# Three of seven indicators on VectorE, two-operation angles, and a new order of the linear layers

**Profile.** One profiled execution on the slowest core, in us unless ns is written; L12 is line 12 of the kernel. 1 busy time (PEld: TensorE's weight loads), 2 busy tenths in 40 slices (PEclk: granted clock), 3 DMA queues, 4 the chain that ended last, 5 costly groups with the idle time before them and its releaser, 6 DMA issues.

```text
span 1217.2 us, 22271 instructions
## 1 busy us (share of the span) xinstructions
PE 1179.8 (97%) x6848; PEld 1034.2 (85%) x6848; DVE 968.9 (80%) x2011; ACT 830.0 (68%) x2257; POOL 583.2 (48%) x667
## 2 busy tenths in 40 slices
PE   6887899999999999999999999999999999999997
PEld 4776788888888888888888888888888888888885
DVE  6775478888888888888888888888888888888885
ACT  4324677777777777777777777777777777776772
POOL 5998344444445444445444445444454444453330
PEclk9998999999999999999999999999999999999998
DMA  8577798733333323333334433334333233333310
GB/s 308 186 218 236 226 284 270 237 83 101 109 107 94 101 82 108 109 101 100 95 86 109 109 97 103 85 97 109 107 94 104 80 106 109 102 88 91 83 53 27
DMA packets 209721, 151.87 MB, mean 125 GB/s; under 512 B 139834, under 2 KB 179003, under 8 KB 207555
## 3 DMA queue, kind: packets, MB, share of 16 engines
q1 hardware_dynamic: 42514, 114.52, 28.6%
q10 hardware_dynamic: 166768, 34.88, 13.9%
q0 software_dynamic: 320, 1.05, 0.2%
HBM read 144.11 MB, written 39.86 MB: 151 GB/s over the span
## 4 chain that ended last, share of the span: by engine, by line
PE 91%; POOL 5%; ACT 1%; DVE 1%; issue 1%; ACTq 0%; DVEq 0%; POOLq 0%
PE pt L979 11%; PE sc L813 6%; PE sc L814 6%; PE sc L815 6%; PE py L813 6%; PE py L815 6%; PE py L814 6%; PE po L813 5%; PE po L815 5%; PE po L814 5%; PE pq L815 5%; PE pq L813 5%; PE pq L814 5%; PE pkv L813 3%; PE pkv L815 3%; PE pkv L814 3%
## 5 line engine op out<-in xcount | busy, mean ns | idle before, releaser
L505 ACT ACTIVATE ph<-pt 128x512 fp32r<-128x512 f32 x320 | 190.0, 594 | 105.2 <-PE py L815 71.8
L1114 DVE TENSOR_TENSOR pl<-pt,ph 128x512 fp32r<-128x512 f32 x320 | 218.5, 683 | 43.2 <-ACT ph L505 43.2
L1389 DVE SCALAR_TENSOR_TENSOR acc<-po,inv_total,acc 128x512 f32<-128x512 f32 x256 | 191.6, 748 | 23.3 <-issue 16.6
L813 PE MATMUL sc<-kh,qh 128*128 128x320 f32 x512 | 163.6, 319 | 3.5 <-DVE ql L1114 2.3
L416 POOL TENSOR_SCALAR k_mean<-sums 128x1 f32<-128x1 f32 x64 | 12.2, 191 | 322.5 <-ACT squares L610 322.4
L814 PE MATMUL sc<-kl,qh 128*128 128x320 f32 x512 | 158.8, 310 | 0.0
L815 PE MATMUL sc<-kh,ql 128*128 128x320 f32 x512 | 158.2, 309 | 0.0
L1314 DVE CUSTOM_DVE_ANT_0 probs<-sc,mask_u 128x640 f32<-128x640 f32 x128 | 104.6, 817 | 54.5 <-PE sc L815 54.4
L1314 DVE CUSTOM_DVE_ANT_0 w_first<-sc,mask_u 128x640 f32<-128x640 f32 x128 | 104.6, 817 | 50.4 <-PE sc L815 50.3
L448 POOL TENSOR_TENSOR vl<-v_raw,vh 128x512 fp32r<-128x512 f32 x64 | 83.5, 1304 | 78.8 <-ACT vh L505 78.8
L437 POOL TENSOR_TENSOR w_first<-w_first 128x512 f32<-128x512 f32 x64 | 83.4, 1303 | 78.7 <-DVE w_first L1330 78.7
(11 more groups left out here) (258 smaller groups left out, 3330.8 us busy)
## 6 DMA issues: line engine op xcount, KB each, us to landing
kv_batch<-in_pages SPq DMA_DIRECT2D x128, 256.0 KB, 3.8
x_unit<-x_parts SPq DMA_DIRECT2D x62, 512.0 KB, 4.1
w_raw_u<-in_w_units SPq DMA_DIRECT2D x56, 320.0 KB, 4.7
k_raw<-kv_batch ACTq DMA_DIRECT2D x64, 256.0 KB, 3.6
v_raw<-kv_batch ACTq DMA_DIRECT2D x64, 256.0 KB, 2.8
mask_u<-mask_rows SPq DMA_DIRECT2D x64, 256.0 KB, 3.3
x_parts<-parts SPq DMA_DIRECT2D x6, 512.0 KB, 4.9
w_first<-in_w_units SPq DMA_DIRECT2D x1, 2560.0 KB, 9.3
```

Of the source, the lines that this page charges most:

```text
L505: return act.activation(dst, src, ACT.Copy, **kw)
L813: pe.matmul(bank, hi, mhi, start=first, stop=False)
L1114: return dve.tensor_tensor(dst, src, hi, ALU.subtract)
L1389: dve.scalar_tensor_tensor(out=acc[:, u % B, :], in0=po[:, :], scalar=inv_total[:, u % 2, h:h + 1], in1=acc[:, u % B, :], op0=ALU.mult, op ...
```

**Starting point.**

| | before |
|---|---|
| median of 3 runs | 1219.7 us (1218.65 to 1222.15) |
| the profiled execution, its span | 1218.89 us, 1217.2 us |
| busy PE, DVE, ACT, POOL | 97%, 80%, 68%, 48% |
| busy in the first 160 us: PE, DVE, ACT, POOL | 131.75, 97.57, 69.78, 120.33 us |

**Task.**

```python
lora_delta = lora_B @ lora_A * (LORA_ALPHA / LORA_RANK)
cb = codebook / max(abs(codebook))                       # 8 codes
normalized = (weight + lora_delta) / exp(scale_log)      # 512 x 512, groups of 128
thresholds = (cb[:-1] + cb[1:]) * 0.5                    # 7 thresholds
quantized = cb[searchsorted(thresholds, normalized)]
w_eff = ((quantized - normalized) + normalized) * scale + lora_delta
x = x + x @ w_eff.T
x = x + attention(x)      # q, k, v, RMSNorm, rotary, paged cache, softmax, Wo
```

**Modification.** GpSimd makes indicators 0 to 3 of each block and VectorE 4 to 6, already multiplied by their jump, so that VectorE's sum of these is a plain addition. Single-operation instructions of the angles get a second operation that changes nothing. Three small loads (lora factors, log scales) go from ScalarE's queue to GpSimd's, two small loads of SyncE's stand later, and the lists of all four engines are put in a new order.

```diff
+        OVER_POOL = 4
@@ angles()
-                link(pool.tensor_scalar(turn[:, :, :], turn[:, :, :], MAGIC, None, ALU.subtract))
+                link(pool.tensor_scalar(turn[:, :, :], turn[:, :, :], 1.0, -MAGIC, ALU.mult, ALU.add))
                 for part in (PI_1, PI_2, PI_3):
-                    link(pool.tensor_scalar(cosv[:, :, :], turn[:, :, :], -part, None, ALU.mult))
+                    link(pool.tensor_scalar(cosv[:, :, :], turn[:, :, :], -part, 1.0, ALU.mult, ALU.mult))
@@ thresholds(k)
+                pool.wait_ge(S["rescaled"], k + 1)
-                for t in range(NCODE - 1):
+                for t in range(OVER_POOL):
@@ GpSimd's list
+            pool.dma_start(la[:, :], lora_a).then_inc(S["ld_lora"], 16)
+            pool.dma_start(lbt[:, :], lora_b_t).then_inc(S["ld_lora"], 16)
+            pool.dma_start(slog[:, :], scale_log).then_inc(S["ld_slog"], 16)
...
+            scales()
             adapter_rows(0)
-            scales()
+            normalise(0)
             adapter_rows(1)
-            normalise(0)
             normalise(1)
             thresholds(0)
-            angles()
             normalise(2)
             thresholds(1)
+            angles()
+            thresholds(2)
             normalise(3)
-            thresholds(2)
             thresholds(3)
             rope_tables()
@@ ScalarE's list
-            act.dma_start(slog[:, :], scale_log).then_inc(S["ld_slog"], 16)
-            act.dma_start(la[:, :], lora_a).then_inc(S["ld_lora"], 16)
-            act.dma_start(lbt[:, :], lora_b_t).then_inc(S["ld_lora"], 16)
...
             w0_high(0)
             w0_high(1)
+            w0_high(2)
+            w0_high(3)
+            w0_high(4)
             weff_high(3)
...
@@ TensorE's list
             first_chunks(0)
             lora_delta(0)
+            first_chunks(1)
             lora_delta(1)
             lora_delta(2)
+            first_chunks(2)
             lora_delta(3)
-            first_chunks(1)
-            first_chunks(2)
             first_chunks(3)
...
@@ sum_jumps(k, first, last)
-                for t in range(max(first, 1), last):
+                for t in range(max(first, 1), min(last, OVER_POOL)):
...
+                for t in range(max(first, OVER_POOL), last):
+                    dve.wait_ge(S["over_own"], (NCODE - 1 - OVER_POOL) * k + t - OVER_POOL + 1)
+                    dve.wait_ge(S["coded"], done + t)
+                    dve.tensor_tensor(code, over[k % 2][:, t, :], code, ALU.add).then_inc(S["coded"], 1)
+
+            def own_indicators(k):
...
+                for t in range(OVER_POOL, NCODE - 1):
+                    dve.tensor_scalar(over[k % 2][:, t, :], w2n[:, k, :], thr[:, t:t + 1], jump[:, t:t + 1],
+                                      ALU.is_gt, ALU.mult).then_inc(S["over_own"], 1)
```

More of the change, by code:

```diff
@@ L187, in program @@
             weff_lo hid_done hid_hi hid_lo chunk_done xh_new xl_new x_first_hi x_first_lo x3_done
-            delta_done normed pool_step over_done coded weff_done weff_hi mask_done mask_step mask_sent
+            delta_done normed pool_step over_done over_own rescaled coded weff_done weff_hi mask_done mask_step mask_sent
             trig_in trig_abs trig_out tabs_done rows_turned rows_done x_sent0 x_sent1
@@ L268, in _ @@
                 sp.dma_start(xs[:, c, 0:HALF], x_t[c * P:(c + 1) * P, 0:HALF]).then_inc(S[f"ld_x0{c}"], 16)
-                if c == 0:
+                if c == 1:
                     sp.dma_start(ids_i[:, 0, :], ids0.partition_broadcast(P)).then_inc(S["ld_ids"], 16)
                     sp.dma_start(ids_i[:, 1, :], ids1.partition_broadcast(P)).then_inc(S["ld_ids"], 16)
-                if c == 1:
+                if c == 3:
                     sp.dma_start(cb_raw[:, :], codebook.partition_broadcast(P)).then_inc(S["ld_cb"], 16)
@@ L368, in rope_tables @@
             def rope_tables():
-                link(pool.tensor_scalar(nws[:, :, 0, :], nw[:, :, 1, :], -1.0, None, ALU.mult))
+                link(pool.tensor_scalar(nws[:, :, 0, :], nw[:, :, 1, :], -1.0, 1.0, ALU.mult, ALU.mult))
                 link(pool.tensor_copy(nws[:, :, 1, :], nw[:, :, 0, :]))
@@ L390, in normalise @@
                 per_group = rscale[:, k * GROUPS:(k + 1) * GROUPS].unsqueeze(2).broadcast_to([P, GROUPS, DM // GROUPS])
-                link(pool.tensor_tensor(by_group(w2n[:, k, :]), by_group(w2n[:, k, :]), per_group, ALU.mult))
+                pool.tensor_tensor(by_group(w2n[:, k, :]), by_group(w2n[:, k, :]), per_group, ALU.mult)\
+                    .then_inc(S["rescaled"], 1)
                 own_cols = delta[:, k, k * P:(k + 1) * P]
@@ L702, in _ @@
             x_high(1)
+            delta_half(0)
             x_high(2)
+            x1_high(0)
             x_high(3)
-            delta_half(0)
+            x1_high(1)
             delta_half(1)
             delta_half(2)
-            x1_high(0)
-            x1_high(1)
             x1_high(2)
+            x1_high(3)
             delta_half(3)
-            x1_high(3)
             w1_high(0)
+            w1_high(1)
             adapter_a_high(0)
             adapter_b_high(0)
+            w1_high(2)
             hidden_high(0)
-            w1_high(1)
-            adapter_b_high(1)
+            hidden_high(1)
             rows_high(0, 0)
             rows_high(0, 1)
-            hidden_high(1)
-            w1_high(2)
+            w1_high(3)
             adapter_a_high(1)
             rows_high(0, 2)
+            adapter_b_high(1)
             rows_high(0, 3)
-            w1_high(3)
             rows_high(1, 0)
@@ L729, in _ @@
             rows_high(1, 2)
+            rows_high(1, 3)
             hidden_high(2)
-            rows_high(1, 3)
-            hidden_high(3)
             weff_high(0)
@@ L735, in _ @@
             rows_high(2, 1)
+            rows_high(2, 2)
+            hidden_high(3)
+            weff_high(1)
             sines()
-            weff_high(1)
-            rows_high(2, 2)
             rows_high(2, 3)
@@ L746, in _ @@
             w0_high(1)
+            w0_high(2)
+            w0_high(3)
+            w0_high(4)
             weff_high(3)
+            w0_high(5)
+            w0_high(6)
+            first_high(0)
             first_keys()
-            w0_high(2)
-            first_high(0)
-            w0_high(3)
             first_high(1)
             first_high(2)
-            w0_high(4)
-            w0_high(5)
+            v_load(0)
             first_high(3)
             last_high(0, 0)
-            w0_high(6)
             last_high(0, 1)
             last_high(0, 2)
-            v_load(0)
             k_squares(0)
@@ L764, in _ @@
             last_high(0, 3)
+            q_squares(0)
+            k_high(0)
             rows_out(0)
             rows_out(1)
-            q_squares(0)
-            k_high(0)
             new_k_high(0)
@@ L1026, in _ @@
             adapter(0, 1)
+            adapters(1)
             adapter(0, 2)
             adapter(0, 3)
-            adapters(1)
             chunk(1, 1)
-            chunk(1, 2)
-            chunk(1, 3)
             adapter(1, 0)
             adapter(1, 1)
+            chunk(1, 2)
             adapter(1, 2)
+            chunk(1, 3)
+            chunk(2, 0)
             adapter(1, 3)
             hidden(2)
-            chunk(2, 0)
             chunk(2, 1)
-            adapter(2, 0)
-            adapter(2, 1)
             chunk(2, 2)
@@ L1044, in _ @@
             chunk(2, 3)
+            adapter(2, 0)
+            adapter(2, 1)
+            adapter(2, 2)
             weff(0)
-            adapter(2, 2)
+            chunk(3, 0)
             adapter(2, 3)
-            chunk(3, 0)
             chunk(3, 1)
@@ L1054, in _ @@
             adapter(3, 1)
+            weff(2)
             adapter(3, 2)
-            weff(2)
             adapter(3, 3)
@@ L1064, in _ @@
             project_q(0, 0, C)
+            chunk(5, 0)
+            turn_k(0)
             turn_rows(0)
             turn_rows(1)
-            chunk(5, 0)
             chunk(5, 1)
-            turn_k(0)
             turn_rows(2)
@@ L1246, in sum_jumps @@
             def sum_jumps(k, first, last):
-                n, done = (NCODE - 1) * k, CODED * k
+                n, done = OVER_POOL * k, CODED * k
                 if first == 0:
@@ L1259, in sum_jumps @@
                                              op0=ALU.mult, op1=ALU.add).then_inc(S["coded"], 1)
+                for t in range(max(first, OVER_POOL), last):
[3 more added lines that the diff above has]
+            def own_indicators(k):
+                dve.wait_ge(S["rescaled"], k + 1)
+                wait(dve, "coded", CODED * (k - 1) if k >= 2 else 0)
+                if k == 1:
+                    dve.wait_ge(S["x_lo"], C)
+                    dve.wait_ge(S["x1_lo"], C)
+                for t in range(OVER_POOL, NCODE - 1):
+                    dve.tensor_scalar(over[k % 2][:, t, :], w2n[:, k, :], thr[:, t:t + 1], jump[:, t:t + 1],
```

(67 more changed lines are left out.)

**Estimate beforehand.** The prediction took GpSimd, ending last from about 19 to 113 us, as the bound until TensorE's own work binds. Gaps of 9.9 us plus 5.1 us of slow clock made 15.0 us gained: 1205 us, 8 in 10 between 1200 and 1211.

**After the run.** The kernel now needs 0.57% less time.

The changed kernel takes 1210.5 us, the median of seven runs (1209.2 to 1216.5), against 1219.6 us (1217.5 to 1222.2, seven runs). The ratio is 0.9943 with a 95% interval of 0.9929 to 0.9957, so 5 to 9 us are gained, and the two medians lie 9.1 us apart. The profiled execution took 1212.65 us, 2.1 us more than the median; its span is 1210.9 us, 6.3 us shorter than the span before.

A forecast was written before the change was run, and what follows sets the result against it.

The forecast's parts named there:

- GpSimd is thus some 23 us shorter, more than TensorE can use.: GpSimd's list, about 19 to 113 us: 19.0 us of indicators, 3.4 and about 0.9 us of angles; TensorE's work soon binds.
- The gaps, 3.7 + 6.2 = 9.9 us.: TensorE's waits before layer 1's second half (3.7 us) and before the first key projection (6.2 us), all counted as gain.
- The slow clock, 5.1 us.: TensorE behind the two gaps, at granted 0.83 and 0.66: at most 0.17 and 0.34 of ten microseconds each regained.
- The start, counted with nothing.: Lora factors leave the head of ScalarE's queue, which may start it a little earlier; nothing counted.
- VectorE's twelve operations, 7.5 us, mostly hidden.: Indicators moved to VectorE, about 7.5 us at 0.63 us each; VectorE idle a quarter of this stretch, so mostly hidden.
- The attention that "keeps its work and should simply begin earlier".: Attention behind the linear layers: same work, simply starting earlier; no separate size given.

**Why the forecast was too large.**

The direction and the main mechanism were right: GpSimd's indicators set the pace of the linear layers, and relieving it lets the attention begin earlier. The moved work alone (four of seven indicators left on GpSimd, two-operation forms, every list in its old order) took the kernel from 1220.2 to 1214.1 us (0.9947, interval 0.9930 to 0.9963), which is not told apart from the whole change (0.9943). It brought the first score maximum, VectorE's first step of the attention's softmax, 6.4 of 8.4 us earlier. That is the main cause of the measured gain; the new order gives a part too, since with it, and with its late start and late sines undone, the kernel took 1209.5 us on the same chip. The size was wrong: 15.0 us were summed up from two gaps of TensorE and the slow clock behind them, 9.1 us lie between the medians, and 7.0 us is what the ratio of 0.9943 makes.

- **"GpSimd is thus some 23 us shorter, more than TensorE can use."** This is the step that failed. The work got shorter, by 18.7 us from the first normalising to the last indicator (71.4 to 52.75 us), but its end, GpSimd's low halves of the first attention weights, moved only 7.0 us (117.7 to 110.7 us): the work began 5.6 us later, at 27.73 us, behind reciprocal scales that VectorE now makes later, and stood 6.35 us for the cosines, which come late in ScalarE's list. TensorE still stood 1.5 us for a low half before the first key projection; the prediction took the duration of the list for the time of its end. With the late start and the late sines both undone the low halves ended at 106.5 us, that wait for GpSimd was gone, and the first score maximum came another 2.5 us earlier (122.2 us), at 1209.5 us. So this step is worth some 2.5 us there, and the rest lies in the terms below.
- **The gaps, 3.7 + 6.2 = 9.9 us.** Too large. The first of them went and the second fell to 1.5 us, but waits of 1.3 and 0.7 us came in their stead and one of 0.4 us went: 6.8 us. A third gap, 3.4 us at the hidden layer, was not counted and fell to 0.8 us. That was not GpSimd's doing: with the moved work alone, where TensorE came to the first adapter at 27.1 us (26.9 before the change), it was still 3.1 us; in the kernel before with half its page copies left out, where TensorE happened to come there at 30.5 us, it was 0.9 us.
- **The slow clock, 5.1 us.** Nearly right. Behind the gap of 3.7 us eight steps from one matmul to the next took 3.41 us before the change, at 0.43 us each, and would take 1.82 us at the usual 0.23: 1.6 us lost. The key projection behind the gap of 6.2 us took 2.70 us and takes 1.51, and eight steps of the query projection lost 1.5 us: 2.7 us. These 4.3 us are gone, and with them 1.6 us behind the hidden layer's gap.
- **The start, counted with nothing.** It has a sign, and it is the other one: the first matmul came 4.6 us later, since the low half of the first tokens now stood behind all four chunks of the first weight, the last of which VectorE could use only at 11.05 us. Most of it came back at the hidden layer's gap, 2.6 us of waiting and 1.6 us of slow clock. So it cost little: with those low halves put back, the first matmul came at 7.4 us, but TensorE then ran out of tokens, stood 2.6 us, ran at a granted 0.66, and the first score maximum came only 1.1 us earlier, hardly more than two traces with the same lists differ (0.8 and 1.1 us).
- **VectorE's twelve operations, 7.5 us, mostly hidden.** They took 9.5 us (5.5 and 4.0 us), and they were hidden: with them left out the time was 1210.6 us against 1210.5, although VectorE had been 96% busy from 50 to 100 us.
- **The attention that "keeps its work and should simply begin earlier".** It did not begin earlier by all that was got. From the first key projection to the first score maximum 2.7 us of slow clock went, but the stretch is only 1.3 us shorter (20.1 and 18.8 us). The first score maximum came 8.4 us earlier, the end of the profiled execution 6.3 us. Half of the page copies left out, before and after, left a gain of 7.9 us, so these are not the cause. Two kernels with equal lists from there on took 106.6 and 110.8 us from the first score maximum to the same token load, so 2.1 us in one trace are within its scatter; the cause stays open.

The sum, from rows: waits 9.4 us (6.8 and 2.6) and slow clock 5.9 us (4.3 and 1.6) make 15.3 us, as much as was forecast but in part from another gap. A later start takes 4.6 us, and two remainders that no run explains 0.9 us before the first key projection and 1.4 us behind it: 8.4 us are left at the first score maximum. 2.1 us of that were lost in this profiled execution by its end.

**What to carry to other kernels.**

When an engine that works through a fixed list is relieved, follow its list to the end and ask at each wait who will be last now: the shortened work is worth only as much as the step behind it moves, and here the sines of another engine, and in the old order its high halves too, stood there with waits of 4 to 8 us. Before a gap is counted as a gain, ask what made it: the hidden layer's gap closed in every kernel in which TensorE came there late, whether GpSimd had been relieved or not. And a head start of one engine is worth little if its next operands are not there: in the three kernels here that undid the late start within the new order TensorE stood 2.1 to 2.9 us, and the granted mean from 20 to 30 us was 0.66 to 0.72.

**What was not expected of the hardware.**

**The same instruction on VectorE took 1.3 us beside GpSimd's work and 0.5 us while GpSimd stood idle.** VectorE's indicators of the changed kernel, three to a line, the first while GpSimd works, the second while it stands idle (85.55 us lies in its wait from 81.10 to 87.45):

```profile
58.05 3.80 DVE L1276 TENSOR_SCALAR over<-acc,thr,jump 128x512 f32<-128x512 f32 x3
...
85.55 1.45 DVE L1276 TENSOR_SCALAR xs<-acc,thr,jump 128x512 f32<-128x512 f32 x3
```

and GpSimd beside the first:

```profile
58.10 1.28 POOL L365 TENSOR_TENSOR ang<-ang,cosv 128x512 f32<-128x512 f32 x1
59.47 0.67 POOL L364 TENSOR_SCALAR cosv<-turn 128x512 f32<-128x512 f32 x1
60.23 1.34 POOL L365 TENSOR_TENSOR ang<-ang,cosv 128x512 f32<-128x512 f32 x1
```

3.80 us against 1.45 us for three, 1.27 us and 0.48 us for one. The Trainium skill's page "SBUF — State Buffer", section "SBUF: two separate sides", says that a GpSimd operation and a VectorE operation that runs in a two-port mode, or reads two tensors from SBUF while GpSimd reads there too, share a pair of ports as an exclusive lock, and that the one that comes second waits for the other's whole instruction. The trace agrees in kind; which mode these operations ran in, and that GpSimd alone made the difference, no run here shows. In this kernel work moved from GpSimd to VectorE was thus dearest while GpSimd was still busy.

**A one-operation form on GpSimd is dearer than the two-operation form of the same tile.** The same product, 128x512, took 1.75 us before and 0.68 us after a factor of 1.0 was added to it; the subtraction of the angles went from 1.50 to 0.68 us.

**The lower clock came with a stand, and once without one.** With VectorE's first low halves put back in their old place TensorE's matmuls followed one another by 0.43 us from 7.4 to 10.1 us and by 0.23 us until its products ran out; after a stand of 2.63 us they followed by 0.43 us from 21.4 to about 28 us, and the granted mean from 20 to 30 us was 0.66, between the levels of 1.2 and 2.4 GHz. But the kernel before, with half its page copies left out, fell too, with no wait over 0.7 us behind its first matmul, where the kernel before did not, on the same lists. Its windows with all copies and then with half of them (length; busy PE, PEld, DVE, ACT, POOL; granted clock, DMA share, GB/s):

```profile
20.00:30.00 10.00, 10.00 (x48) 8.20 (x47) 6.56 (x12) 2.49 (x5) 8.97 (x8) 1.00 1.02 372
```

```profile
20.00:30.00 10.00, 10.00 (x35) 7.87 (x35) 6.42 (x11) 2.50 (x5) 7.60 (x8) 0.78 1.02 373
```

The first adapter came at 30.5 instead of 26.9 us, the first score maximum only 1.1 us later (134.2 and 133.1). So it is not shown that the earlier start or the stand alone brought the lower clock. The granted mean does not show every slow stretch either: in the changed kernel the first matmuls, from 13.4 to 18.3 us, were 0.43 us apart, and the mean from 10 to 20 us is 1.00.
